# Three reorderings in a fused mixer and expert kernel: evacuations, weight requests and an index copy

### What is the reference?

```python
def mixer(x, W_in, conv_w, conv_b, W_x, W_dt, b_dt, W_out):       # x: 2 x 8192 x 1024
    xs, z = split(x @ W_in.T)                                      # 2048 + 2048
    xc = silu(causal_conv4(xs) + conv_b)
    a = softplus((xc @ W_x[:32].T) @ W_dt.T + b_dt)
    return (xc * a * silu(z)) @ W_out.T + x
def ffn(x, W_router, W1, b1, Wo, bo, gamma, beta):                 # 4 experts, top 1
    e = argmax(x @ W_router)
    h = gelu(x @ W1[e] + b1[e])                                    # 1024 -> 4096
    return layernorm(h @ Wo + bo + x) * gamma + beta
x = x + layernorm(mixer(layernorm(x)))
x = x + layernorm(ffn(layernorm(x)))
```

### What does the change do?

VectorE evacuates tile 13 ahead of tile 12's residual, tile 14 ahead of tile 13's residual, and the first half of tile 15 ahead of tile 14's residual; the residual then stands ahead of tile 15's second half. GpSimd asks for weight blocks 4 to 7 between tile 15's two deviations and not after both. The copy of the gather indices `idxw` moves ahead of three small table operations. No operation is added or removed.

```diff
@@ pool @@
                 rstd(17 + i, 128, S["rs2_pl"], xt[sl][:, D:D + 1])
+                if i == NT - 1:
+                    g.wait_ge(S["op_pe"], NT)
+                    for n in range(4, 8):
+                        load_w1(g, n)
                 g.wait_ge(S["bn2_ve"], i + 1)
                 rstd(col, 128, S["rs3_pl"], nm[:, col:col + 1])
-            g.wait_ge(S["op_pe"], NT)
-            for n in range(4, 8):
-                load_w1(g, n)
             for i in range(3):
                 g.wait_ge(SL[i], 16 * ((NT - 1 - i) // 3 + 1))
             g.wait_ge(S["idx_ve"], 1)
@@ dve @@
             dve_bias(v, 14)
+            for half in range(2):
+                fa += 1
+                dve_evac(v, fa, 2 + half, 13, half)
+            dve_mean(v, 13)
             dve_residual(v, 12)
             dve_bias(v, 15)
-            for t in (13, 14):
-                for half in range(2):
-                    fa += 1
-                    dve_evac(v, fa, 2 * (t - 12) + half, t, half)
-                dve_mean(v, t)
-                dve_affine(v, after, t)
-                dve_residual(v, t)
+            dve_affine(v, after, 13)
+            for half in range(2):
+                fa += 1
+                dve_evac(v, fa, 4 + half, 14, half)
+            dve_mean(v, 14)
+            dve_residual(v, 13)
+            dve_affine(v, after, 14)
             z, x2, k = Y[3], T["x2g0"], 8 * 15
             v.wait_ge(GG[0], 64)
             v.tensor_scalar(x2[:, 0:D], x2[:, 0:D], x2[:, D:D + 1], None, ALU.add)
-            for half in range(2):
-                fa += 1
-                dve_evac(v, fa, 6 + half, 15, half)
+            dve_evac(v, fa + 1, 6, 15, 0)
+            dve_residual(v, 14)
+            dve_evac(v, fa + 2, 7, 15, 1)
             v.wait_ge(YS[3], 32)
             dve_mean(v, 15)
@@ dve_tables @@
             after(v.tensor_add(mp, mp, eq))
+            v.wait_ge(S["ix_pe"], 1)
+            v.tensor_copy(T["idxw"][:], PS[7][:, 256:256 + NCH]).then_inc(S["idx_ve"], 1)
             after(v.tensor_tensor(t1, mp, by_slot(con(K_E512, 4)), ALU.mult))
             after(v.reduce_sum(red, t1.rearrange("p e w -> p w e"), axis=AX.X))
             v.tensor_scalar(T["ebi"][:], red, 1.0 / 16.0, None, ALU.mult)
-            v.wait_ge(S["ix_pe"], 1)
-            v.tensor_copy(T["idxw"][:], PS[7][:, 256:256 + NCH]).then_inc(S["idx_ve"], 1)
```

### What did one profiled run look like?

The page is one execution under the profiler, slowest core; times in us unless marked ns, Lnnn a source line. Parts: engine busy times, 40 slices in busy tenths (PEclk is TensorE's granted clock), DMA queues, the critical chain, the costliest instruction groups (busy, mean ns, idle before and its releaser), DMA issues.

```text
span 987.5 us, 18622 instructions; the slowest of 8 cores (981.2 to 987.5 us)
## 1 busy us (share of the span) xinstructions
PE 925.7 (94%) x6447; PEld 547.1 (55%) x6447; DVE 631.3 (64%) x1641; ACT 502.3 (51%) x942; POOL 229.6 (23%) x385
## 2 busy tenths in 40 slices
PE   3999999999999999958999999999999999999992
PEld 3444444444434555527888888888885444444440
DVE  5798777787866888772366666666660320357964
ACT  4575445888746774223456555555552000168643
POOL 4332211111022222234111111111114102226530
PEclk8999999999999999968999999999999999999996
DMA  9966557656359656375266777777778959987751
GB/s 218 212 145 138 86 71 116 107 94 107 54 74 188 156 160 155 124 117 161 58 107 112 127 126 116 122 113 125 121 117 147 279 76 141 164 209 234 238 180 59
DMA packets 54100, 134.69 MB, mean 136 GB/s; under 512 B 7988, under 2 KB 16308, under 8 KB 54007
## 3 DMA queue, kind: packets, MB, share of 16 engines
q0 software_dynamic: 41568, 102.37, 57.0%
q1 hardware_dynamic: 12440, 31.14, 11.2%
HBM read 180.50 MB, written 20.99 MB: 204 GB/s over the span
## 4 chain that ended last, share of the span: by engine, by line
PE 70%; DVE 11%; DMA 7%; issue 5%; ACT 3%; POOL 2%; DVEq 0%; POOLq 0%; ACTq 0%
PE ps L847 23%; PE ps L665 22%; PE ps L615 10%; PE ps L745 7%; PE ps L832 4%; DMA x2g<-x_tok,idxc 3%; DMA y_out<-Y,idxc 2%; DVE st L872 1%; DMA x<-x_loc 1%; DVE st L873 1%; PE ps L817 1%; DMA win<-w_in_t 1%; PE ps L735 1%; DVE Y L1059 1%; PE ps L720 1%
## 5 line engine op out<-in xcount | busy, mean ns | idle before, releaser
L665 PE MATMUL ps<-lnT,win 128*128 128x512 bf16 (+1 forms) x1152 | 232.8, 357 | 4.7 <-ACT xs L1445 2.5
L1492 ACT ACTIVATE h<-ps,b1w 128x256 f32 (+1 forms) x352 | 157.3, 447 | 143.2 <-PE ps L847 93.1
L665 PEld LDWEIGHTS ps<-lnT,win 128*128 128x128 bf16 x1152 | 100.7, 98 | 125.9 <-issue 13.6
L847 PE MATMUL ps<-xsT,wc 128*128 128x256 bf16 (+1 forms) x1344 | 127.4, 255 | 0.0
L1107 DVE SCALAR_TENSOR_TENSOR acc<-xs,conv_w,acc 128x512 f32<-128x512 bf16 x180 | 121.8, 746 | 0.0
L847 PEld LDWEIGHTS ps<-xsT,wc 128*128 128x128 bf16 x1344 | 115.0, 98 | 10.8
L745 PE MATMUL ps<-wout,y 128*128 128x512 bf16 x512 | 117.6, 383 | 0.0
L1228 DVE COPY wc<-wq 128x512 bf16 x336 | 93.2, 298 | 36.3 <-PE ps L832 6.4
L1398 ACT ACTIVATE junk<-Y,fsc 128x1024 bf16<-128x1024 f32 x32 | 36.5, 1142 | 147.4 <-DVE fsc L1076 133.1
L615 PE MATMUL ps<-wq,h 128*128 128x512 bf16 x512 | 110.7, 379 | 0.0
L847 PE MATMUL ps<-xsT,wd 128*128 128x256 bf16 x672 | 98.0, 272 | 2.0 <-DVE wc L1228 0.3
(11 more groups left out here) (191 smaller groups left out, 1169.6 us busy)
## 6 DMA issues: line engine op xcount, KB each, us to landing
wq<-w_t POOLq DMA_DIRECT2D x56, 512.0 KB, 5.4
x<-x_loc SPq DMA_DIRECT2D x32, 512.0 KB, 6.4
win<-w_in_t POOLq DMA_DIRECT2D x64, 256.0 KB, 5.0
x_tok<-x SPq DMA_DIRECT2D x16, 512.5 KB, 9.7
wq<-wo_t POOLq DMA_DIRECT2D x16, 512.0 KB, 8.2
h<-wo_t POOLq DMA_DIRECT2D x7, 1024.0 KB, 19.8
wout<-w_out_t POOLq DMA_DIRECT2D x8, 512.0 KB, 7.2
ln_tok<-ln SPq DMA_DIRECT2D x16, 256.0 KB, 3.8
```

Of the source, the lines that this page charges most:

```text
L665: ins = t.matmul(PS[q % 4][:, 0:n], win[slot][:, 128 * k:128 * (k + 1)], lnT[:, k, c0:c0 + n], start=(k == 0), stop=(k == 7))
L847: ins = t.matmul(ps_slot(s), wc_place(g, s)[:, 128 * k:128 * (k + 1)], xs_slot(s)[:, 4 * kh + k, :], start=(kh == 0 and k == 0 and s < 7), ...
L1492: s.activation(h[:, bass.ds(v + hrow(m), width(w))], ps, AF.Gelu, bias=T["b1w"][:, 32 * w + m:32 * w + m + 1]).then_inc(S["g_act"], 1)
```

### How fast was the old version?

| | |
|---|---|
| median of 3 runs | 991.35 us (988.43 to 991.79) |
| the profiled execution | 989.34 us |
| its span on the slowest core | 987.5 us (all cores 981.2 to 987.5) |
| busy: TensorE / VectorE / ScalarE / GpSimd | 94% / 64% / 51% / 23% |
| granted TensorE clock, slowest core | 0.975 |

### Faster or slower?

Change in run time: -0.49%.

The kernel after takes 985.75 us (median of 4 runs, 985.23 to 986.77) against 991.57 us for the kernel before, measured beside it. The ratio is 0.9951, with a 95% interval of 0.9929 to 0.9973, so about 4.9 us or 0.5% are gone: the kernel is faster, and whether by a little over or a little under 0.5% is open. The forecast was 983.0 us.

What follows compares the result with a forecast made beforehand. The prediction took TensorE to bound most of the kernel, except at the seam and the tail. It summed 3.5 + 4.8 = 8.3 us, from 991.35 to 983.0 us, between 979.5 and 987.5.

Steps and rivals of the forecast that it cites:

- the tail: End of kernel: last evacuation starts at 968.1 with TensorE's end, not ending VectorE's lag at 972.92; 4.8 us gained, 14.6 us stay.
- VectorE's wait for ScalarE (3.54 us): Kernel's end: VectorE emptied its last bank late because it waited 3.54 us for ScalarE's pass over tile 14 before tile 15.
- tile 14's affine operation (gamma): Kernel's end: with tile 13's evacuation before tile 12's residual, this should begin some 6 us sooner, its residual falling before 968.
- The seam term, 3.5 us: Between mixer and experts: of 4.3 us faster first gather, 3.5 us counted, as the first expert's matmuls need four chunks.
- the forecast's 4.3 us of flight: Seam: weight blocks asked for 4.3 us earlier leave the first gather an empty ring, 3.4 us to land instead of 7.7.
- The way to slower that was named: Blocks hold tile 15's rows past 440, gathers start 7 us late, tail gains nothing: about 998 us; slower 0.03.
- The index copy: Seam: moving the index copy earlier was counted as a few tenths of a us, inside the 3.5 us.

### Why was the prediction right at the tail and wrong at the seam?

**The main cause of the gain is the tail.** With VectorE's new order at the end as the only change the kernel took 0.9950 of the time before (0.9932 to 0.9968), the whole change 0.9951 (0.9929 to 0.9973). The tail is the stretch from TensorE's end to the end of the span. The forecast said that the last evacuation would start with TensorE's end, 4.8 us sooner, with 14.6 us behind it. On the slowest core before, TensorE's end to the end of the span was 19.43 us; after, it is 14.60 to 14.65 us on every core, 4.8 us less. The reading that carried this was that VectorE's wait for ScalarE (3.54 us) stood ahead of a bank that TensorE had by then filled. That held step by step: tile 14's affine operation (gamma) was to start some 6 us sooner and started 9.8 us ahead of TensorE's end instead of 4.0, and the last evacuation now waits for TensorE alone.

**The 4.8 us are the slowest core's.** Before, this stretch lasted 15.4 to 19.4 us by core, 17.5 in the mean, so the mean core gained 2.9 us. The metric is the slowest core, and the slowest before (987.5 us) was also the one with the longest tail; so it was in the execution with the weight requests alone moved (987.4 us, tail 19.5). That fits a gain near 4.8 and not near 2.9. The forecast read one core's tail in one execution and took it for the time's; that the core which sets the metric also had the longest tail was good luck, as nothing in the forecast checked it.

**The seam term, 3.5 us, was mis-sized: it is nothing.** The seam is the stretch from the mixer's last tile to the first expert matmul, and its times below are counted from one point, the start of GpSimd's last operation of tile 15's first deviation. The forecast's step was: the weight blocks crowd the DMA engines, the first gather flies 7.7 us where a free one takes 3.4, so blocks asked for 4.3 us earlier give a gather that much faster. The flight did shorten, in the mean of eight cores from 8.3 to 4.6 us up to TensorE's first transpose. What the sum left out is that the gather also waits for tile 15's normalised rows in DRAM, the `ln_tok` store. Before, that store landed 11.8 us after its issue, at 439.5 us, just when the indices were written (439.4); on the seven cores that have the number it landed between 0.1 us before and 1.2 us after them. Both inputs of the gather arrived together, and the earlier blocks pushed one of them back. After, the store landed 14.1 to 18.6 us after its issue, the gathers started 22.6 us instead of 18.8 us after that point, and that took back 3.7 us, all that the shorter flight gave. The first matmul then needed four chunks that came one behind the other (1.1 us more). With the requests for the blocks as the only change the kernel took 1.0004 of the time before (0.9985 to 1.0022).

**Why the store was late.** The blocks slowed a store that stood ahead of it, and they slowed the store itself. SyncE's `x_tok` store of tile 15 (512.5 KB), asked for 4.2 us before the `ln_tok` store, took 4.1 to 8.4 us before (on the seven cores that have the number) and 11.8 to 19.6 us after, beside the 4 MB of the blocks. The `ln_tok` store came behind it in the same ring, the queue of one engine's requests. With only two of the four blocks early, the gathers' extra wait fell from 4.2 to 1.8 us. With the `ln_tok` store issued first and all blocks early, it landed after 10.5 us in the mean instead of 16.3, the gathers started at once behind the index copy, the first expert matmul came 3.9 us sooner than in the kernel after, and the kernel took 982.87 us. The Trainium skill's page "DMA: Bandwidth & Descriptors" (section "Queues, rings and completion order") says that on each DMA engine descriptors are consumed in ring order, and that the engine takes the rings it has work for in turn, packet by packet. The runs are in keeping with both: swapping two stores of one ring moved one by 5.7 us, and beside the early blocks of another ring a store that took at most 11.4 us without them took as much as 19.6 us and was not stopped.

These landing times also differ between executions without any early block. With only VectorE's order changed, and the blocks asked for as before, tile 15's `x_tok` store took 4.3 to 11.4 us (seven cores), and tile 14's, asked for over 10 us ahead of the blocks, up to 13.5. No run here shows why.

**What of the 3.5 us was there.** With the `ln_tok` store first, the gathers started 18.5 us after that point, as in the kernel before (18.8), and the gather's flight was 4.3 us where it had been 8.3. So the forecast's 4.3 us of flight were nearly there (4.0). The chunks then came singly, which took back 1.6 us (5.2 instead of 3.6 us from the first transpose to the first expert matmul). What is left is 2.7 us at the seam against the kernel before, behind an order of two stores that the change didn't touch. In time, this kernel's median is 2.3 us below that of the kernel with only VectorE's order changed (985.16), but their intervals overlap.

**The way to slower that was named came true by half.** The forecast's strongest way to a slower kernel had the blocks hold back tile 15's rows and the gathers start 7 us late. They started 3.7 us late in the mean (on one core 6.2). The forecast set it beside a tail that fails, and gave both together 3 chances in 100; the delay by itself, which only cancels the seam's gain, was not weighed as a case of its own, and it is what happened.

**The index copy** was taken as a few tenths. With the `ln_tok` store issued first the gathers started 18.5 us after that point against 18.8 before, 0.4 us. In the kernel after the index copy is worth nothing: the indices wait for the store on every core (5.2 us from copy to gather instead of 1.09).

**Chunks that come singly cost TensorE some clock too.** The windows view, core 0 after, then core 3 before (columns: stretch, its length, busy us of TensorE, weight loads, VectorE, ScalarE, GpSimd, granted clock, DMA share, GB/s):

```profile
447.00:452.00 5.00, 3.26 (x26) 2.50 (x27) 2.08 (x3) 0.00 (x0) 3.65 (x5) 0.50 0.86 197
452.00:456.00 4.00, 4.00 (x24) 3.00 (x23) 0.69 (x1) 0.37 (x1) 1.77 (x2) 0.50 0.70 187
```

```profile
448.20:451.80 3.60, 3.49 (x32) 3.20 (x33) 1.95 (x3) 0.00 (x0) 1.23 (x2) 0.50 0.48 190
451.80:454.00 2.20, 2.20 (x19) 1.80 (x17) 0.81 (x2) 0.45 (x1) 1.66 (x3) 0.76 0.63 169
```

The first 16 expert matmuls, in the kernel before:

```profile
451.84 2.41 PE L832 MATMUL ps<-xsT,wa 128*128 128x256 bf16 x16
```

After idle times of 7.5 and 4.8 us the clock is granted at 0.50, the 1.2 GHz level. Before, the 32 transposes ran as one piece and the clock rose within the first expert matmuls (0.76 in that stretch), of which the first 16 took 2.41 us. After, the chunks came singly with gaps between them, and the first 16 took 3.62 us, still at 0.50. The length of the pause does not decide this: with the `ln_tok` store first TensorE stood idle for 0.59 us only ahead of the first transpose, the chunks came singly too, the clock was granted at 0.50 from 446.1 to 451.5 us, and the first 16 took 3.62 us again. From the first expert matmul to TensorE's end the slowest core needed 517.6 us after against 516.2 before; in the mean of the eight cores it is 516.7 against 516.2, too little to be a finding in single executions.

**The sum.** Forecast 3.5 + 4.8 = 8.3 us; measured about 0 at the seam and 4.8 at the tail of the slowest core. The whole is 4.9 us by the ratio, 5.8 by the medians of four runs each, and 4.3 against the 990.06 us of 27 later runs of the kernel before. The time of 985.75 us lies inside the stated 979.5 to 987.5, 2.75 us above the 983.0. That says nothing for the seam: with its term at nothing the same sum gives 986.6 us, which the range takes in as well.

### What carries over to other kernels?

Before moving a transfer earlier, list every input of the wait that is to be shortened, with the time at which each arrives: if two arrive together, making one faster at the other's cost gains nothing. When requests move ahead of stores, look up which store somebody waits for and put that one first in its ring. At the end of a kernel, look for the engine whose last wait names a helper and not the main engine; an order in which its last wait ends with TensorE was worth the whole lag of the slowest core here.

### What did the runs show that was not expected?

A median over two landings hid the decisive one: the `ln_tok` stores from 418 to 448 us in the kernel before show 7.7 us to landing as their median, which lies midway between 3.6 us (tile 14, no blocks beside it) and 11.8 us (tile 15, beside the blocks). With tile 15's `ln_tok` store issued ahead of its `x_tok` store, this 256 KB store took 8 to 12 us beside 4 MB of weight blocks even with nothing of its own ring ahead. And the tail's length differed by 4 us between cores that run the same program on the same amount of data, as long as VectorE lagged behind TensorE; once its last wait ended with TensorE the spread was 0.05 us in the kernel after, and 0.5 us at most in the three other kernels with this order.
